# Row sets gathered one superblock ahead, and fewer of them, in a recommendation kernel

### Which function is being tuned?

```python
deg = segment_sum(ones(E), dst, N);  dis = where(deg > 0, rsqrt(max(deg, 1)), 0)
norm = dis[src] * dis[dst]
x = node_emb; out = x / 4
for _ in range(3):                                  # layers
    x = segment_sum(x[src] * norm[:, None], dst, N)
    out = out + x / 4
ce = cate_table[cate_features.T] * (cate_features.T != 0)[..., None]   # 5 rows of a 1250 x 64 table
cate_emb = layer_norm(ce.reshape(E, 320) @ Wc + bc)
cont_emb = layer_norm(batch_norm(cont_features.T) @ Wq + bq)
seq = layer_norm(relu(concat([cate_emb, cont_emb])) @ Wm + bm)
y = concat([out[src], out[dst], seq]) @ Wf + bf
```

### Which lines change?

The loop over the degree superblocks is written out, one entry per superblock. Before, GpSimd gathered the row sets of superblock i while that superblock ran; now rows_of(i + 1) is called in the body of superblock i, and in the active superblock and the node stages it stands in front of GpSimd's waits for the active list and for the node maximum. The plan of `cats` is new: 44 sets in place of 57 (27 in place of 28 up to the close of the degrees, 1 in place of 2 in its node stage, 2 new ones in the flag superblock, 2 in place of 5 at the active list, 12 in place of 22 in the layers). The indices of all row sets are loaded in one DMA at the start and no longer per superblock; to make room, ys and yd share the memory of keys. The steps at which the layer norm's stages are placed in a superblock move by two or three. GpSimd's first gather waits for the end of the setup.

```diff
@@ -77,17 +77,18 @@
 def superblocks():
     plan = [(1, [dict(first=True)])]
-    plan += [(RS_DEG // 2, [dict(cats=(0, 1, 2), graph=(0, 0), project=True), dict(cats=(0, 1), graph=(0, 1), project=True)])]
-    plan += [(1, [dict(cats=(0, 1, 2), graph=(0, RS_DEG - 1), close=0)])]
-    plan += [(1, [dict(cats=(0, 1), nodes=0)])]
-    plan += [(1, [dict(flags=True)]), (1, [dict()]), (1, [dict(scale=True)]), (1, [dict()]), (3, [dict(), dict()])]
-    plan += [(1, [dict(cats=(0, 1, 2), active=True)]), (1, [dict(cats=(0, 1))])]
+    for r in range(RS_DEG - 1):
+        plan += [(1, [dict(cats=(0, 1) if r % 2 else (0, 1, 2), graph=(0, r), project=r)])]
+    plan += [(1, [dict(cats=(0, 1), graph=(0, RS_DEG - 1), close=0)])]
+    plan += [(1, [dict(cats=(2,), nodes=0)])]
+    plan += [(1, [dict(cats=(0, 1), flags=True)]), (1, [dict()]), (1, [dict(scale=True)])] + [(1, [dict()])] * 7
+    plan += [(1, [dict(active=True)]), (1, [dict(cats=(0, 1))])]
     for n in range(1, LAYERS + 1):
-        for r in range(RS2):
-            plan += [(1, [dict(cats=(0,), graph=(n, r), **(dict(close=n) if r == RS2 - 1 else {}))])]
-        plan += [(1, [dict(cats=(0, 1, 2), nodes=n)])]
+        for r, cats in enumerate((((2,) if n == 1 else ()), (), (0,))):
+            plan += [(1, [dict(cats=cats, graph=(n, r), **(dict(close=n) if r == RS2 - 1 else {}))])]
+        plan += [(1, [dict(cats=(1, 2), nodes=n)])]
         if n < LAYERS:
-            plan += [(1, [dict(cats=(0, 1))])]
+            plan += [(1, [dict(cats=(0,))])]
     rest = NSB - sum(n * len(p) for n, p in plan)
     plan += [(1, [dict()])] * (rest % 2)
     plan += [(rest // 2 - 1, [dict(), dict()])]
...
@@ -95,13 +96,29 @@
     return plan
+def gathering():
+
+    cats, i = {}, 0
+    for n, sbs in superblocks():
+        for p in sbs:
+            if p.get("cats"):
+                assert n == 1
+                cats[i] = p["cats"]
+            i += 1
+        i += (n - 1) * len(sbs)
+    return cats
+
+
+NSLOT = 1 + max(gathering())
+
+
 XROWS = 6 * CONT
 XPARTS = ((0, 0), (0, 1), (0, 2), (1, 0), (1, 1), (2, 0))
-AT_PE = dict(variance=(8, 13), feature=(19, 26), product=(21, 28))
-AT_ACT = dict(lo=(0, 1), square=(3, 4), rstd=(9, 14), relu=(12, 17), feature=(20, 27), zsquare=(24, 31))
-AT_DVE = dict(parts=(10, 12), normalise=(21, 26), bias=(32, 39), zvariance=(41, 46))
+AT_PE = dict(variance=(11, 16), feature=(21, 28), product=(24, 31))
+AT_ACT = dict(lo=(0, 1), square=(3, 4), rstd=(12, 17), relu=(15, 20), feature=(22, 29), zsquare=(27, 34))
+AT_DVE = dict(parts=(10, 12), normalise=(24, 29), bias=(35, 42), zvariance=(43, 48))
 AT_CATS = (24, 40, 46)
 AT_NODES = (10, 18, 26, 34, 42)
 AT_NODES_LOAD = (0, 1, 12, 20, 28)
...
@@ -221,7 +238,7 @@
         iota_i = sb("iota_i", [P, 2, HALF], i32)
         iota16 = sb("iota16", [P, HI], f16)
         zero_l = sb("zero_l", [P, P], f16)
-        slot_c = [sb(f"slot_cate{q}", [P, len(CATS), TILES], i32) for q in range(2)]
+        slot_c = sb("slot_cate", [P, NSLOT, len(CATS), TILES], i32)
         ident16 = sb("ident16", [P, P], f16)
         ident = sb("ident", [P, P])
         w4 = sb("w4", [128, 4])
...
@@ -371,8 +387,6 @@
                     if "graph" in at:
                         n, r = at["graph"]
                         at["graph"] = (n, 2 * it + r)
-                    if at.pop("project", False):
-                        at["project"] = (it, k)
                     close = at.pop("close", None)
                     body(len(sbs) * it + (i + k), (i + k) % 2, it + (i + k) // 2, **at)
                     if close is not None:
...
@@ -437,6 +450,7 @@
                 par(v3[:, k, :], rows(v, D, 128))
             par(bfb[:, :], rows(bf, 1, P))
+            sp.dma_start(slot_c[:, :, :, :], cate_tiles[0:NSLOT, :, :].rearrange("s p (c t) -> p s c t", c=CATE)[:, :, CATE - len(CATS):CATE, :]).then_inc(s_slots, 16)
             sp.wait_ge(s_cateh, 1)
             sp.dma_start(cate16_d, cate_h).then_inc(s_store, 16)
             sp.wait_ge(s_t16, 1)
...
@@ -461,14 +475,10 @@
                 sp.wait_ge(s_cxp, k + 1)
                 sp.dma_start(cxp_d[k].rearrange("s (c k) -> s c k", c=CONT), cont_part).then_inc(s_store, 16)
-            def load_tiles(i, q):
-                sp.dma_start(slot_c[q][:, :, :], cate_tiles[ds(i, 1), :, :].rearrange("o p (c t) -> (o p) c t", c=CATE)[:, CATE - len(CATS):CATE, :]).then_inc(t_ci[q], 16)
-
             sp.wait_ge(s_prep, 1)
             sp.wait_ge(s_store, 64)
             load_features(0, 0)
             load(1, 1)
-            load_tiles(1, 1)
             def body(i, q, u, cats=(), first=False, graph=None, project=None, nodes=None, flags=False, scale=False, active=False, last=False):
                 prev = not first
...
@@ -480,15 +490,10 @@
                 sp.wait_ge(t_C, i * NB)
                 sp.sem_inc(s_own["sp"], 1)
                 load(i + 1, 1 - q)
-                sp.wait_ge(t_ohfree, i * NKT + RING)
-                sp.sem_inc(s_own["sp"], 1)
-                load_tiles(i + 1, 1 - q)
             schedule(sp, body, lambda n: None)
-            for q in range(2):
-                sp.wait_ge(t_ci[q], NSB // 2 * 16)
             sp.wait_ge(s_y, 1)
-            sp.dma_start(y, ys[:, :]).then_inc(s_out, 16)
+            sp.dma_start(y, ys).then_inc(s_out, 16)
             sp.wait_ge(s_out, 16)
...
@@ -544,13 +549,15 @@
                 for t in range(TOP):
                     gather(gath[h][:, t, :], u_d[n - 1], slot[h][:, t:t + 1], s_gath[k][h])
-            def rows_of(g, used, q, u):
-
-                pool.wait_ge(t_ci[q], (u + (1 if q else 0)) * 16)
-                pool.wait_ge(t_rowsfree[g], used + PRIME)
-                pool.sem_inc(s_own["pool"], 1)
-                for t in range(TILES):
-                    gather(rowsT[g][:, t, :], T16_d[g], slot_c[q][:, LOADED.index(CATS[g]), t:t + 1], t_rows[g])
+            def rows_of(i):
+
+                for g in (gathering().get(i, ()) if i not in asked else ()):
+                    pool.wait_ge(t_rowsfree[g], sum(g in c for k, c in gathering().items() if k < i) + PRIME)
+                    for t in range(TILES):
+                        gather(rowsT[g][:, t, :], T16_d[g], slot_c[:, i, LOADED.index(CATS[g]), t:t + 1], t_rows[g])
+                asked.add(i)
+
+            asked = set()
             def flag_gathers():
...
@@ -568,29 +575,24 @@
             registers = {}
             def body(i, q, u, cats=(), first=False, graph=None, project=None, nodes=None, flags=False, scale=False, active=False, last=False):
-                ways = [lambda g=g, used=used: rows_of(g, used, q, u) for g, used in cats]
-                layer = graph and graph[0]
                 if flags:
                     flag_gathers()
-                if layer:
-                    graph_gathers(*graph, 0)
-                for rows in ways[:1]:
-                    rows()
-                if layer:
-                    graph_gathers(*graph, 1)
+                if graph and graph[0]:
+                    for h in range(2):
+                        graph_gathers(*graph, h)
                 if active:
                     pool.wait_ge(s_cnt2, 1)
                     G.partition_all_reduce(cnt2[:, 1:2], cnt2[:, 0:1], P, RMAX).then_inc(s_call2, 1)
-                if nodes and nodes < LAYERS:
-                    reduce_max(nodes)
-                for rows in ways[1:]:
-                    rows()
-                if nodes and nodes < LAYERS:
-                    store_table(nodes)
+                if isinstance(i, int):
+                    rows_of(i + 1)
                 if active:
                     pool.wait_ge(s_nr2, 1)
                     registers["more"] = pool.value_load(nround2[0:1, 1:2], min_val=0, max_val=ROUNDS_MAX - RS2)
+                    rows_of(i + 2)
                     pool.wait_ge(s_act, 1)
+                if nodes and nodes < LAYERS:
+                    reduce_max(nodes)
+                    store_table(nodes)
                 if nodes == LAYERS:
                     out_gathers()
...
@@ -654,9 +656,12 @@
                 for h in range(2):
                     pool.wait_ge(s_dsc[h], rounds * (16 * TOP))
                     pool.sem_inc(s_own["pool"], 1)
-                pool.dma_start(yd[:, :], yd_d.rearrange("(p c) o -> p (c o)", p=P)).then_inc(s_ydl, 16)
+                pool.dma_start(yd, yd_d.rearrange("(p c) o -> p (c o)", p=P)).then_inc(s_ydl, 16)
             pool.wait_ge(s_t16st, 16 * len(CATS))
+            pool.wait_ge(s_slots, 16)
+            pool.wait_ge(s_prep, 1)
+            pool.wait_ge(s_store, 64)
             schedule(pool, body, between)
```

More of the change, by code:

```diff
@@ L239, in rec_kernel @@
         dlast = sb("dlast", [P, 1])
-        ys = sb("ys", [P, COLS])
-        yd = sb("yd", [P, COLS])
+        ys, yd = (keys[:, a, :, :].rearrange("p h c -> p (h c)") for a in range(2))
         bstat = sb("bstat", [P, 4, CONT])
@@ L333, in rec_kernel @@
         t_cx = [sem(f"t_cx_loaded{q}") for q in range(2)]
```

(23 more changed lines are left out.)

### What does the profiler show before the change?

How to read it: one execution, slowest core, us unless ns; L and a number is a source line. 1 busy time by engine, 2 the same in 40 slices (tenths; PEclk the granted TensorE clock), 3 DMA queues, 4 the chain that set the end, 5 groups by cost and what they waited for, 6 DMA issues and landing times.

```text
span 3887.8 us, 63259 instructions
## 1 busy us (share of the span) xinstructions
PE 3355.1 (86%) x15858; PEld 1659.8 (43%) x15858; DVE 3330.1 (86%) x8018; ACT 1289.9 (33%) x2367; POOL 2905.3 (75%) x2109
## 2 busy tenths in 40 slices
PE   1388888994777859899999999999999999999997
PEld 0154443441443434444444444444444444444443
DVE  3788789994665746899999999999999999999997
ACT  2022223331444536333333333333333333333333
POOL 0087778777877778688888877787778778777877
PEclk9978889996888979999999999999999999999998
DMA  2244432122122222222222222222222222221221
GB/s 107 101 103 104 99 90 55 44 57 49 39 53 51 39 50 55 56 57 49 51 57 46 54 56 45 55 56 46 55 55 45 56 55 45 56 55 46 56 54 28
DMA packets 133462, 226.63 MB, mean 58 GB/s; under 512 B 98867, under 2 KB 104931, under 8 KB 116972
## 3 DMA queue, kind: packets, MB, share of 16 engines
q1 hardware_dynamic: 50895, 185.60, 14.1%
q0 software_dynamic: 74672, 22.79, 8.3%
q10 hardware_dynamic: 7780, 17.00, 1.7%
HBM read 209.90 MB, written 13.04 MB: 57 GB/s over the span
## 4 chain that ended last, share of the span: by engine, by line
POOL 61%; issue 18%; PE 12%; DMA 4%; DVE 3%; another core or an unknown queue 1%; ACT 1%; POOLq 0%; DVEq 0%; ACTq 0%; SPq 0%
POOL ys L518 35%; POOL sqj L518 6%; POOL gdst L518 6%; POOL yd_d L628 5%; PE bank L777 5%; POOL wide L518 4%; POOL gath L518 3%; PE bank L709 2%; POOL nodemem L518 2%; PE bank L724 1%; PE bank L754 1%; DMA cxp_d<-wide 1%; DMA gath<-u_d,listmem 1%; PE bank L712 1%
## 5 line engine op out<-in xcount | busy, mean ns | idle before, releaser
L777 PE MATMUL bank<-wide,T 125*128 125x500 f16 x11360 | 2642.6, 380 | 79.8 <-DVE wide L1434 79.1
L1434 DVE TENSOR_SCALAR wide<-wide 125x1000 f16<-125x1000 f16 x5680 | 2364.2, 471 | 134.8 <-PE bank L777 119.9
L777 PEld LDWEIGHTS bank<-wide,T 125*128 125x128 f16 x11360 | 1094.1, 100 | 1446.3 <-issue 213.5
L518 POOL DMA_INDIRECT ys<-out_d,ends x1000 | 1388.7, 1389 | 355.5 <-issue 355.5
L518 POOL DMA_INDIRECT wide<-T_d,slot_cate x376 | 507.8, 1351 | 257.2 <-issue 212.2
L857 ACT ACTIVATE wide<-bank,sc_i 64x500 f32<-64x500 f32 x250 | 157.3, 671 | 952.1 <-PE bank L777 950.5
L754 PE MATMUL bank<-SQ,blockones 128*128 128x500 f32 x500 | 289.4, 663 | 117.5 <-ACT SQ L863 115.5
L863 ACT ACTIVATE SQ<-X 128x500 f32<-128x500 f32 x250 | 153.9, 619 | 490.9 <-DVE X L1374 490.8
L876 ACT ACTIVATE wide<-wide,b,g 128x500 f32<-128x500 f32 x250 | 200.7, 803 | 342.6 <-DVE wide L1383 342.2
L518 POOL DMA_INDIRECT sqj<-dis_d,listmem x160 | 244.0, 1525 | 66.9 <-issue 64.3
L760 PEld LDWEIGHTS bank<-wm,wide 128*125 128x125 f32 x2000 | 268.1, 196 | 40.4 <-ACT wide L876 3.6
(11 more groups left out here) (218 smaller groups left out, 1842.6 us busy)
## 6 DMA issues: line engine op xcount, KB each, us to landing
wide<-cate_d SPq DMA_DIRECT2D x125, 1220.7 KB
ys<-out_d,ends POOLq DMA_INDIRECT x1000, 3.0
nodemem<-in_node ACTq DMA_DIRECT2D x50, 312.5 KB, 3.6
wide<-cxp_d SPq DMA_DIRECT2D x750, 15.6 KB
wide<-T_d,slot_cate POOLq DMA_INDIRECT x376
cxp_d<-wide SPq DMA_DIRECT2D x3, 1953.1 KB
wide<-in_cont SPq DMA_DIRECT2D x1, 3906.2 KB
u_d<-nodemem POOLq DMA_DIRECT2D x3, 976.6 KB, 6.5
```

The costliest lines, as they stand in the source:

```text
L518: G.indirect_dma_start(out=out, out_offset=None, in_=table, in_offset=bass.IndirectOffsetOnAxis(index, 0)).then_inc(done, 16)
L777: ins = mm(psA[q][b][:, 0:BLK], lhsT=T16[:, j, c, :], rhs=onehot[kt % RING][:, b * BLK:(b + 1) * BLK], start=kt == 0, stop=kt == count - 1 ...
L1434: V.tensor_scalar(onehot[kt % RING], cate_b[q][:, c, :], float(P * jj), None, ALU.is_equal).then_inc(t_oh, 1 if kt < count - 1 else 1 + sk ...
```

### How fast was the old version?

| | before |
|---|---|
| median of 3 runs | 3882.45 us (3878.04 to 3892.55) |
| profiled execution | 3890.55 us, span 3887.8 us |
| busy: PE, DVE, POOL, ACT | 86%, 86%, 75%, 33% of the span |
| chain that ended last | POOL 61% (ys gathers 35%), issue 18%, PE 12%, DMA 4% |
| one-hots L1434 | 5680, 2364.2 us busy |
| row gathers into wide and nodemem | 456 = 57 sets of 8 |

### What was predicted before the run?

GpSimd was taken as the limit before the node output's store and its gathers as setting the tail; 95 us from layers, 30 from flags and 30 from the active stage gave 155 us, tail unchanged: 3725 us, range 3660 to 3805.

### Faster or slower?

The kernel now needs 3.1% more time.

| | before | after |
|---|---|---|
| median | 3885.5 us | 4005.9 us |
| ratio | | 1.031 (95%: 1.027 to 1.035) |
| node output stored (GpSimd's DMA) | 1569.0 us | 1439.7 us |
| yd loaded back, end of the tail | 3877.3 us | 4003.9 us |
| one indirect DMA into the y sums, mean | 1.389 us | 1.567 us |

A forecast was written before the change was run, and what follows sets the result against it.

The forecast's parts named there:

- The tail is unchanged, 2308 us: From the node output's store to the end: GpSimd's last gathers take 2308 us, which the change leaves alone.
- The forecast's rival: Layers held by the serial chain from pass to table to gathers, one-hots paid in full: 3943 us; slower had 0.04.
- The store of the node output comes 155 us earlier: Ahead of the tail: savings in layers, flag start and active stage start this store about 155 us earlier.
- The layers were to give 95 us: Three layers: 165 us each from store to store in place of 197, about 95 us in all.
- The active stage was to give 30 us: Where the active list is made: fewer row sets there give another 30 us.
- The flags were to start 30 us sooner: End of the degree stage: fewer row sets ahead of it let the flags start some 30 us sooner.
- 61 us of one-hots go into idle time: VectorE: the removed row sets come back as 130 one-hots at 0.471 us, 61 us, into idle time.
- the two streams end some 10 us ahead of the tail: Tail: TensorE and VectorE, 97% busy beside GpSimd's gathers, end some 10 us earlier than GpSimd.

### Why was the prediction wrong?

**The main cause.** The change moves the stages of the layer norm by two or three steps within a superblock, and that slows the indirect DMAs of GpSimd's tail: the 1000 into the y sums from 1.389 to 1.567 us, the other 320 from 1.37 to 1.68. The tail, which ends last, grows from 2308 to 2563 us. With the old places put back, and all the rest of the change kept, the kernel takes 3740 us, 3.7% faster than before; with the new places alone the kernel before takes 4136 us (one run). Two moves of VectorE are to blame, those of the bias add and of the variance sum: with normalise alone of VectorE's stages at its new place the kernel takes 3762 us, with those two alone 3974 us (one run each, TensorE's and ScalarE's places new in both). The two were not moved one by one.

**How it works, as far as shown.** The one-hots of VectorE (tensor_scalar, fp16, from SBUF to SBUF) and GpSimd's preparation of an indirect DMA get in each other's way. Alone, behind the end of VectorE's work, such a DMA takes 1.20 us on GpSimd. Under a run of one-hots there are two states. In one it takes 1.31 us, and the one-hots 0.394 to 0.404 us on average. In the other it is held for 4.4 us, to the end of the run, and the one-hots take 0.34 us. The held gathers come in a chain: each of the 53 behind the last variance sum follows one that was held through the five one-hots ahead of that sum, and starts 0.40 us into the run because that one ends there. The others follow a gather that was not held, and mostly start at 1.38 us. So the start and the state of the gather ahead can't be told apart here; the start alone is not the rule, since 31 gathers that began 0.40 us into the five one-hots took 1.4 us. The new order has such a held gather in 53 of 86 runs, the old one in none of 86. Each time cost 3.0 us for the held gather (4.35 on average in place of 1.31) and 1.1 us for the one ahead of it (2.34 in place of 1.24), some 220 us in 53 runs of the tail (estimate), out of 256.

The Trainium skill describes a contention of this kind in SBUF — State Buffer, Who interferes with whom: VectorE in a 2-port mode, which tensor_scalar can enter, and GpSimd exclude each other from a shared pair of ports, and "Issue order, not op shape, decides who blocks." The trace agrees with that sentence: the same gather under the same kind of run took 1.31 or 4.38 us. That these ports are what is fought over is not shown here; no run tells in which mode the one-hots ran. The page has the pair held for one instruction; here a gather waits through twelve, and the trace doesn't show why GpSimd isn't let in between two of them.

**"The tail is unchanged, 2308 us": the step that failed.** The forecast took the gathers as work with a fixed price, since their number and code did not change. Their price hangs on VectorE's order beside them. The diff does change that order, for every superblock to the last. The forecast's rival (a serial chain in the layers) was not what happened either.

**"The store of the node output comes 155 us earlier": right in kind, 129 us in size, and the parts made up for each other.** With the old places it was 157 us. Of the parts:
- The layers were to give 95 us, at 165 us each. They gave 114: 33 in the first, from its first gathers to its table (143 us, 176 before), 40 and 41 in the others, from store to store (168 and 155 us, 209 and 196 before). Row sets did hold them: before, GpSimd gathered rows right up to the output store, and now it waits 14.5 us there for VectorE's last sum. TensorE is 92% to 100% busy in each 100 us of the layers after, which makes it the likely limit now.
- The active stage was to give 30 us and gave 26, from the table store ahead of it to the first gathers of a layer (50 us, 76 before).
- The flags were to start 30 us sooner. They started at 604 us (601 before): the chain of waits now runs over the loads of node chunks, 10 to 12 us in each degree superblock. The early row sets took away one wait, and another stood behind it. With the old places they started at 585 us, in the five traces of the changed kernel with TensorE's and ScalarE's places new at 601 to 606: half of the forecast was there, and the places took it. The flag stage itself then took 8 us longer (320 us, 312 before), which was put at nothing.

**"61 us of one-hots go into idle time": right in the main.** After the change the 130 new ones did not show. With the old places TensorE's stream ends last, at 3726 us, some 20 us behind the last gather (3705), so that up to that much of them may have been paid there. Without the moved places the forecast of 3725 us would have been 15 us off. That the two streams end some 10 us ahead of the tail before was read too wide: TensorE ended at 3872.7 us, 5 us ahead of 3877.3.

What stays open: how the moves bring about the first held gather of the chain. That the second bias add and the shift of the categories change places in VectorE's order (shift at step 40, bias add from 39 to 42) fits, but was not tried alone. With four reductions of 0.27 us put into each superblock's runs of twelve one-hots the kernel took 3974 us, little less than 4006: a held gather then ended at the second of them, after 3.2 us, and came as often (52 of 86 runs).

### What carries over to other kernels?

Where GpSimd issues indirect DMAs on the path that sets the end, price them by what VectorE does at the same time, and read every change in VectorE's order, however small, as a change to that price. Two steady pipelines can lock into a good or a bad pattern; the spread of one repeated instruction (mostly 1.2 to 1.4 us, but also 2.3 and 4.4 us) shows it where the mean (1.57) looks like a general slowdown. When a change bundles a new schedule with new places, time the places by themselves: here they hid a gain of 3.7% behind a loss of 3.1%.

### What did the runs show of the hardware?

- Beside a run of twelve fp16 one-hots on VectorE, behind the last variance sum, a gather that followed a held one waited for the whole run, 4.0 to 4.7 us (53 runs); the first gather of the other 33 runs took 1.3 to 1.4 us. With VectorE idle it took 1.20 us.
- VectorE gains where GpSimd loses: 0.34 us for a one-hot with a held gather beside it, 0.40 us with gathers that go through.
- One reduction of 0.27 us between the one-hots did not free a held gather; each of 52 ended at the second, 1.5 us later.
